# Audio tower: one attend block moved between the next batch's score rows, odd features stacked, the tail in pairs of batches

### Which function is being tuned?

```python
# x (8, 750, 80)
g = x[:, idx, :].reshape(8, 746, 400)          # 5 neighbouring frames
y = relu(einsum('blk,ok->blo', g, W) + b)      # (8, 746, 128)
h = (y - mean(y, (0, 1))) * rsqrt(var(y, (0, 1)) + 1e-5) * gamma + beta

z = layernorm(h)
w = softmax(einsum('btk,bsk->bts', z, z), axis=2)    # (8, 746, 746)
h = h + einsum('bts,bsk->btk', w, z)

ll, lh, hl, hh = haar_dwt2(layernorm(h))
f = gelu(interp(ll, 128) @ fc1_w.T + fc1_b) @ fc2_w.T + fc2_b
out = h + haar_idwt2(f, lh, hl, hh)
```

### What was edited?

Three edits. In the context stage, parity 0 has no product of its own for the left-over features of "high by high": of those 96 rows 64 carry weights, and their high part and their low part are stacked in one 128-row operand (`xb_both`, against `w_both`, the high weights twice), so one product does both. ScalarE writes the upper half of the operand, VectorE the lower half, and ScalarE copies the weights twice at the start. In the same stage the readiness of the 128-row part gets a semaphore of its own for every batch, and the transposes of batch 1's inputs stand after the second group of batch 0's parity 0. In attention, the sixth attend of a batch (from batch 1 on) stands between the next batch's first and second row of scores, and the exponentials of row 0 wait only for its first block. In the tail the order on TensorE and VectorE takes batches in pairs.

```diff
--- before.py
+++ after.py
@@ -38,6 +38,7 @@
+HB = 2 * PB
@@ -80,6 +81,7 @@
+        w_both = sb("w_both", [P, C], F32R)
@@ -90,6 +92,7 @@
         xa_lo = [sb(f"xa_lo{u}", [P, NPX + 1], F32R) for u in range(2)]
         xb_hi = [sb(f"xb_hi{u}", [SPAN * PB, NPE], F32R) for u in range(2)]
         xb_lo = [sb(f"xb_lo{u}", [SPAN * PB, NPE], F32R) for u in range(2)]
+        xb_both = [sb(f"xb_both{u}", [P, NPE], F32R) for u in range(2)]
         y = sb("y", [C, (B - 1) * T + TPAD])
         bn = sb("bn", [C, 2 * B + 1, 6])
         bn_part = sb("bn_part", [C, 2])
@@ -185,9 +188,10 @@
+        w_both_ok = sem("w_both_ok")
-        xa0_tr, xa0_hi_ok = sem("xa0_tr"), sem("xa0_hi_ok")
+        xa_tr, xa_hi_ok = sem("xa_tr"), sem("xa_hi_ok")
@@ -225,6 +229,7 @@
+        e0_free = sem("e0_free")
@@ -348,6 +353,7 @@
                 pool.memset(xa_lo[u][:, NPX:NPX + 1].bitcast(FP32), 0.0)
                 pool.memset(xb_hi[u][:, NP:NPE].bitcast(FP32), 0.0)
                 pool.memset(xb_lo[u][:, NP:NPE].bitcast(FP32), 0.0)
+                pool.memset(xb_both[u][:, NP:NPE].bitcast(FP32), 0.0)
             pool.memset(y[:, B * T:], 0.0)
             pool.memset(zt[:, :, :, NPE:], 0.0)
             pool.memset(e[:, :, T:], 1.0)
@@ -439,8 +445,7 @@
                 for j in range(NB):
                     last = nc.tensor.transpose(xa_ps[:, P * j:P * j + XROWS[j]], xin[u][0:XROWS[j], j, 0:P],
                                                ident[0:XROWS[j], 0:XROWS[j]])
-                if isinstance(b, int) and b == 0:
-                    last.then_inc(xa0_tr, 1)
+                last.then_inc(xa_tr, 1)
                 for j in range(NB):
                     last = nc.tensor.transpose(xb_ps[:, P * j:P * j + ROWS[j]], xin[u][0:ROWS[j], j, P:XW],
                                                ident[0:ROWS[j], 0:ROWS[j]])
@@ -452,29 +457,36 @@
                 for par in range(2):
                     if not (isinstance(b, int) and b == 0):
                         pe.wait_ge(y_ok, 2 * b - 1 + par)
-                    k = 0
+                    k, count = 0, 3 * (SPAN + 1) - (par == 0)
                     for w, (xa, xb), ready in ((w_hi, (xa_hi, xb_hi), x_hi_ok), (w_hi, (xa_lo, xb_lo), x_lo_ok),
                                                (w_lo, (xa_hi, xb_hi), None)):
                         first = isinstance(b, int) and b == 0 and par == 0 and k == 0
                         if par == 0 and ready is not None and not first:
                             pe.wait_ge(ready, b + 1)
+                        if par == 0 and ready is None and isinstance(b, int) and b == 0:
+                            pe.wait_ge(x_hi_ok, 1)
                         if ready is None and isinstance(b, int) and b == 0:
                             pe.wait_ge(w_lo_ok, par + 1)
                         for s in range(SPAN + 1):
                             if s < SPAN:
                                 lhs, rhs = w[:, par, s, :], xa[u][:, s:s + NPE]
+                            elif par == 0 and xa is xa_lo:
+                                lhs, rhs = w_both[:, :], xb_both[u][:, :]
+                                if isinstance(b, int) and b == 0:
+                                    pe.wait_ge(w_both_ok, 2)
+                            elif par == 0 and w is w_hi:
+                                continue
                             else:
-                                if first:
-                                    pe.wait_ge(x_hi_ok, 1)
                                 lhs, rhs = w[0:SPAN * PB, par, s, :], xb[u][:, :]
                             last = nc.tensor.matmul(y_ps[:, par, 0:NPE], lhs, rhs,
-                                                    start=(k == 0), stop=(k == 3 * (SPAN + 1) - 1))
+                                                    start=(k == 0), stop=(k == count - 1))
                             k += 1
                         if first:
                             transpose_w(1)
+                        elif par == 0 and w is w_hi and isinstance(b, int) and b == 0:
+                            transpose_x(1, 1, 0)
                     last.then_inc(y_mm, 1)
                     if par == 0 and isinstance(b, int) and b == 0:
-                        transpose_x(1, 1, 0)
                         pe.wait_ge(w_hi_ok, 2)
 
             pe.wait_ge(warm_ok, 1)
@@ -485,7 +497,7 @@
             transpose_w(0)
             transpose_x(0, 0, 0)
             pe.wait_ge(w_hi_ok, 1)
-            pe.wait_ge(xa0_hi_ok, 1)
+            pe.wait_ge(xa_hi_ok, 1)
             pe.wait_ge(cleared, 4)
             context_products(0, 0)
             with pe.Fori(0, B // 2 - 1) as i:
@@ -634,6 +646,8 @@
                     last = nc.tensor.matmul(o_ps[0:cols, par, j * (C + 1):(j + 1) * (C + 1)],
                                             e[0:rows, k, tile_cols(i):tile_cols(i) + cols],
                                             z[zu][0:rows, k, :], start=(k == 0), stop=(k == NT - 1))
+                    if mirrored and i == NT - 1 and k == 0:
+                        last.then_inc(e0_free, 1)
                 if j == NB - 1:
                     last.then_inc(o_mm, 1)
 
@@ -679,13 +693,14 @@
                         transpose_h(b + 1, 0, H_SPLIT)
                     if i == 3:
                         transpose_h(b + 1, H_SPLIT, NT)
-                for i in range(NT):
+                for i in range(NT if b == 0 else NT - 1):
                     attend(b, u, i, mirrored=False)
 
             def attention(b, u, last=False):
 
                 pe.wait_ge(zt_in, 32 * b)
                 upper_scores(b, 0)
+                attend(b - 1, 1 - u, NT - 1)
                 upper_scores(b, 1)
                 mirror(b, 0)
                 upper_scores(b, 2)
@@ -709,7 +724,7 @@
                     pe.wait_ge(ll_t_ok, b)
                     transpose_ll(b - 1, ll_ps)
                     hidden(1)
-                attend(b, u, 5)
+                    attend(b, u, NT - 1)
 
             start_attention()
             early_attention(0, 0)
@@ -742,26 +757,26 @@
 
 
             project(0, 0)
+            project(1, 1)
             hidden(2)
-            project(1, 1)
             transpose_change(0, 0)
+            transpose_change(1, 1)
             hidden(3)
             project(2, 0)
-            transpose_change(1, 1)
+            project(3, 1)
             hidden(4)
-            project(3, 1)
             transpose_change(2, 0)
+            transpose_change(3, 1)
             hidden(5)
             project(4, 0)
-            transpose_change(3, 1)
-            hidden(6)
+            project(5, 1)
             pe.wait_ge(change_ok, 4)
             transpose_ll(B - 1, ll_last_ps)
-            project(5, 1)
+            hidden(6)
             transpose_change(4, 0)
-            project(6, 0)
             pe.wait_ge(ll_last_ok, 1)
             transpose_change(5, 1)
+            project(6, 0)
             hidden(7)
             transpose_change(6, 0)
             project(7, 1)
@@ -786,14 +801,15 @@
 
             def frames_hi(b, u):
                 if isinstance(b, int) and b == 0:
-                    act.wait_ge(xa0_tr, 1)
-                    nc.scalar.activation(xa_hi[u][:, 0:NPX], xa_ps, ACT.Copy).then_inc(xa0_hi_ok, 1)
-                    act.wait_ge(x_tr, 1)
+                    act.wait_ge(xa_tr, 1)
+                    nc.scalar.activation(xa_hi[u][:, 0:NPX], xa_ps, ACT.Copy).then_inc(xa_hi_ok, 1)
                 else:
-                    act.wait_ge(x_tr, b + 1)
+                    act.wait_ge(xa_tr, b + 1)
                     if not (isinstance(b, int) and b == 1):
                         act.wait_ge(y_mm, 2 * b - 2)
-                    nc.scalar.activation(xa_hi[u][:, 0:NPX], xa_ps, ACT.Copy)
+                    nc.scalar.activation(xa_hi[u][:, 0:NPX], xa_ps, ACT.Copy).then_inc(xa_hi_ok, 1)
+                act.wait_ge(x_tr, b + 1)
+                nc.scalar.activation(xb_both[u][0:HB, 0:NP], xb_ps[0:HB, :], ACT.Copy)
                 nc.scalar.activation(xb_hi[u][:, 0:NP], xb_ps, ACT.Copy).then_inc(x_hi_ok, 1)
 
             def relu(b):
@@ -804,6 +820,10 @@
 
             weights_hi(0)
             frames_hi(0, 0)
+            act.wait_ge(w_hi_ok, 1)
+            for at in (0, HB):
+                nc.scalar.activation(w_both[at:at + HB, :], w_hi[0:HB, 0, SPAN, :].bitcast(FP32), ACT.Copy)\
+                  .then_inc(w_both_ok, 1)
             weights_hi(1)
             frames_hi(1, 1)
             act.wait_ge(bias_in, 16)
@@ -847,7 +867,9 @@
 
 
                 act.wait_ge(s_mm, NT * b + i + 1)
-                if i == 0 and not (isinstance(b, int) and b == 0):
+                if i == 0 and b >= 2:
+                    act.wait_ge(e0_free, b - 1)
+                if i == (1 if b >= 2 else 0) and b > 0:
                     act.wait_ge(o_mm, 2 * b)
                 if b < 2:
                     nc.scalar.activation(e[:, i, 0:T].rearrange("p (a n) -> p a n", a=2), s_bufs[i % 2],
@@ -992,13 +1014,11 @@
```

(22 more changed lines are left out.)

### Where does the old version spend its time?

One profiled execution on the slowest core, in us unless ns is written; L12 is line 12 of the kernel. 1 busy time (PEld: TensorE's weight loads), 2 busy tenths in 40 slices (PEclk: granted clock), 3 DMA queues, 4 the chain that ended last, 5 costly groups with the idle time before them and its releaser, 6 DMA issues.

```text
span 199.1 us, 4226 instructions
## 1 busy us (share of the span) xinstructions
PE 189.9 (95%) x1390; PEld 161.0 (81%) x1390; DVE 129.9 (65%) x462; ACT 121.7 (61%) x246; POOL 42.7 (21%) x63
## 2 busy tenths in 40 slices
PE   7999999998899999999999999999999999999991
PEld 2899999995458968978979799799799799666651
DVE  1464444445726387999897877978946606669893
ACT  3454444425776686876779578376584779679430
POOL 2000000001322339244381552422020200020000
PEclk9999999999999999999999999999999999999999
DMA  5563530000000440535507134004006000004436
GB/s 148 123 159 64 118 79 13 0 0 2 2 3 0 79 79 3 101 61 59 102 15 116 30 73 86 0 0 79 3 8 74 0 3 0 0 5 152 136 123 203
DMA packets 34217, 11.46 MB, mean 58 GB/s; under 512 B 27129, under 2 KB 34137, under 8 KB 34201
## 3 DMA queue, kind: packets, MB, share of 16 engines
q1 hardware_dynamic: 33510, 10.61, 25.4%
q10 hardware_dynamic: 690, 0.65, 1.0%
HBM read 3.48 MB, written 3.06 MB: 33 GB/s over the span
## 4 chain that ended last, share of the span: by engine, by line
PE 71%; DVE 12%; ACT 5%; POOL 4%; issue 4%; DMA 1%; DVEq 1%; SPq 0%; POOLq 0%; ACTq 0%
PE bank L634 22%; PE bank L470 17%; PE bank L612 5%; PE bank L666 4%; PE bank L653 3%; DVE z L1144 2%; ACT e L856 2%; PE bank L654 2%; PE bank L423 2%; PE bank L597 2%; PE bank L595 2%; PE bank L596 2%; POOL h_halves L385 2%; DMA ht_halves<-h_halves 1%; PE bank L440 1%
## 5 line engine op out<-in xcount | busy, mean ns | idle before, releaser
L634 PE MATMUL bank<-z,e 128*128 128x129 f32 (+3 forms) x576 | 69.7, 274 | 0.0
L634 PEld LDWEIGHTS bank<-z,e 128*128 128x128 f32 (+3 forms) x576 | 67.0, 188 | 0.2
L856 ACT ACTIVATE e<-bank,shift_c 128x746 f32<-128x746 f32 (+5 forms) x36 | 21.7, 619 | 19.9 <-PE bank L597 19.9
L802 ACT ACTIVATE y<-bank,bias_c 128x373 f32 (+1 forms) x16 | 9.1, 572 | 20.0 <-PE bank L470 20.0
L932 ACT ACTIVATE g<-bank,fc_bias 128x374 f32<-128x374 f32 x32 | 15.7, 578 | 8.3 <-PE bank L654 8.3
L1008 DVE BATCH_NORM_STATS2 bn<-y (+1 forms) x16 | 8.8, 548 | 17.1 <-ACT y L802 17.1
L880 ACT ACTIVATE n<-h,ln_off,ln_rstd 128x128 f32<-128x128 f32 x48 | 19.8, 485 | 0.0
L405 POOL TENSOR_TENSOR ln_rstd<-ln_var,minus_half 128x6 f32<-128x6 f32 x8 | 10.7, 1337 | 37.8 <-DVE ln_mean L1107 37.8
L612 PE MATMUL bank<-ident,e 128*128 128x128 f32 (+3 forms) x90 | 15.1, 276 | 1.6 <-ACT e L856 1.3
L865 ACT ACTIVATE e<-bank 128x640 f32<-128x640 f32 (+4 forms) x30 | 14.4, 482 | 2.7 <-PE bank L612 2.7
L597 PE MATMUL bank<-zt 128*128 128x373 f16 (+2 forms) x54 | 15.4, 286 | 0.0
(11 more groups left out here) (154 smaller groups left out, 364.5 us busy)
## 6 DMA issues: line engine op xcount, KB each, us to landing
out<-r SPq DMA_DIRECT2D x7, 256.0 KB
xin<-in_x SPq DMA_DIRECT2D x8, 160.0 KB
out<-r SPq DMA_DIRECT2D x7, 117.0 KB
xin<-in_x SPq DMA_DIRECT2D x8, 74.4 KB
xin<-in_x SPq DMA_DIRECT2D x16, 32.0 KB
fc_rows<-in_L_ffn_fc_w SPq DMA_DIRECT2D x1, 256.0 KB, 3.1
out<-r ACTq DMA_DIRECT2D x1, 256.0 KB
xin<-in_x SPq DMA_DIRECT2D x8, 29.2 KB
```

Of the source, the lines that this page charges most:

```text
L634: last = nc.tensor.matmul(o_ps[0:cols, par, j * (C + 1):(j + 1) * (C + 1)], e[0:rows, k, tile_cols(i):tile_cols(i) + cols], z[zu][0:rows, ...
L856: nc.scalar.activation(e[:, i, tile_cols(i):T], s_flat[i % 2][:, upper(i)], ACT.Exp, bias=shift_c[:, :]).then_inc(e_ok, 1)
```

### How fast was the old version?

| what | value |
|---|---|
| time, median of 3 runs (lowest to highest) | 201.49 us (201.04 to 201.57) |
| time of the profiled execution | 200.85 us |
| span of the profiled execution | 199.1 us |
| granted TensorE clock, mean | 0.998 |
| PE busy | 189.9 us (95%), 1390 matmuls |
| VectorE busy | 129.9 us (65%) |
| ScalarE busy | 121.7 us (61%) |
| GpSimd busy | 42.7 us (21%) |
| share of PE in the chain that ended last | 71% |
| attend products (L634) | 69.7 us |
| context products (L470), those with high inputs and high weights on 128 rows | 11.5 us |

### What was predicted before the run?

TensorE, busy for 95% of the span, was taken to bound all three places. Gains of 0.7 us (context), 1.4 (attention) and 0 (tail), 2.1 less a little for a new wait, gave 199.5 us, range 198.4 to 200.8.

### What happened to the run time?

Change in run time: -1.2%.

The changed kernel took 198.79 us in the median of four executions (198.2 to 200.26), the kernel before 201.43 us; the ratio is 0.9884, with a 95% interval of 0.9858 to 0.9911. Ten more executions of it, taken later, gave 200.05 us (198.41 to 200.58) beside 201.18 us for the kernel before, a ratio of 0.9935 (0.9911 to 0.9958). Both say faster, by 1.3 to 2.3 us. Executions of the changed kernel differ by 2.1 and 2.2 us within a set, those of the kernel before by 0.5 to 1.0 us, and the reason for that belongs to the result.

The account below looks back on a forecast made before the run.

Parts of the forecast that it names:

- The context stage: Context stage: eight products fewer save 1.4 us, one wait for batch 0's low inputs costs 0.7 us; net gain 0.7 us.
- The first mirror's gap: Attention: of a 0.35 us gap before each first mirror, 0.2 to 0.3 us returns in each of six batches, 1.4 us.
- The new wait of the fourth mirror copy: Attention: this copy now queues behind a later split of z, taking the gain from 2.1 to 2.0 us.
- The transfers of z's transposes: Attention: VectorE's second residual half comes 1.4 us later but hides, since z's transposes landed over 1.5 us before use.
- The prediction's own route to a slower kernel: Attention and tail: late z's transposes cost five batches 0.7 us each, paired tail stalls on GELUs: 202.5 us; slower 0.03.
- The tail: Tail: the same products in another order, with almost no wait to close, gain 0.

### Why the total was right and two of its terms were not

**Main cause.** The kernel is faster by 1.3 to 2.3 us, and 1.5 us of that come from two parts: eight context products less, and fewer separate blocks of project products in the tail. With both and without the attention's part the kernel took 199.49 us, a ratio of 0.9925. The attention's part (the sixth attend moved behind the next batch's first scores) closes gaps worth 1.8 to 2.1 us and gives most or all of it back in waits for the DMA transposes of z, which the scores read: with scores that need no transfer the kernel took 198.13 us, the changed kernel beside it 200.05.

**The context stage: right in both terms.** The prediction was 1.4 us for eight products of 0.17 us, less a single wait of 0.7 us in batch 0, as one pass on ScalarE and one on VectorE come ahead of the low inputs. The two passes took 0.48 and 0.54 us, and the wait was 0.62 us. With this part alone the kernel took 200.53 us where the kernel before took 201.42, 0.8 us less with an interval of 0.4 to 1.2, and in its trace batch 0's first score products started 0.77 us earlier, 0.68 us if counted from the first context product. In the later batches the added passes are hidden, as forecast: no other wait of TensorE for inputs appears.

**The first mirror's gap: right in kind, sized too small.** The prediction took 0.35 us per batch for the gap and let only 0.2 to 0.3 come back, 1.4 us in all, since the second mirror waits for ScalarE too. From first mirror to first mirror it is 13.38 us against 13.70, 0.32 us less, and with waits for transfers taken off, attention is 1.9 to 2.1 us shorter over six batches. The second mirror now starts 0.07 us later than TensorE could (last score product at 141.70, mirror at 141.93, distance 0.16) and that is all that it takes back. The gain hangs on the early release of the exponentials: when they waited for the whole attend, the kernel took 202.1 us, more than before the change. In its profile the distance from first mirror to first mirror was 13.78 us, so that nothing was gained there, and the wait of 1.45 us for batch 2's transfer had come on top. The new wait of the fourth mirror copy, for which the prediction took 0.1 us off, shows in no view of waits.

**The transfers of z's transposes: this step failed.** The prediction said that they landed over 1.5 us before use and that this hides a VectorE chain 1.4 us later. The first half was read from one place and is so for three of the seven batches. In the kernel before, the second transfer of batch 6 was issued at 135.4 us, landed at 138.3, and the scores came at 139.90, 1.6 us later; batches 4 and 5 are alike. But batch 7 had 0.9 us, batch 3 0.8 us (0.1 and 0.3 in two other profiles of the old attention), and batch 2 had 0.05: issued at 81.5, landed at 84.28, scores at 84.33.

Then the change uses this slack from the side that the prediction had not priced. The scores of a batch come earlier by one attend, 1.33 us. The transfers do not come later: from the first mirror to the issue of the second transfer it is 7.2 us before (128.28 to 135.44) and after (126.83 to 134.01), so the delay that the prediction feared is not there. What follows is a wait in every profile with batch 1's attend moved, at batch 2, of 1.09 to 1.45 us; with that one attend put back it was 0.16. Batches 4 to 6 keep 0.3 us, batches 3 and 7 nothing, and where a transfer is late a further 0.2 to 0.7 us is waited (at batches 3 and 7, once at batch 4). In all it is 1.1 to 2.0 us in a profile. The prediction's own route to a slower kernel named this wait, at 0.7 us for each of five batches.

A transfer is late in two ways: it takes longer to land (z's up to 4.5 us instead of 2.8), or longer to issue (up to 2.6 us instead of 1.2 to 1.4), and then the next in the queue starts late. The records of all ten traces show when: of 240 transfers (z's transposes and h's), 59 landed after more than 3.0 us or took more than 1.4 us to issue, and each of the 59 had a load of instructions of 8 or 16 KB in progress or starting within the 2.6 us after its issue, against 27 of the other 181. In the kernel before, such a load falls on batch 7's transfers (view of DMA, 147.5 to 152 us), which landed in 3.6 and 4.2 us and still came 0.9 us before the scores:

```profile
q8 instruction: 1, 0.02, 1.3%
issues: line engine op xcount, KB each, median us to landing
zt<-z_split SPq DMA_TRANSPOSE x2, 3.9
```

In the changed kernel the scores have no such slack there. Its executions scatter over 2.2 us, those of the two kernels with the old attention over 1.0 and 1.2 us, and its first profile, with 1.1 us of waits, was one of the better executions. That the scatter comes from these waits fits and is not shown, since only a profiled execution shows its waits; the first context product alone starts anywhere between 6.4 and 7.3 us.

The Trainium skill, page "DMA: Bandwidth & Descriptors", section "Queues, rings and completion order", says that each DMA engine goes round the queues that have work, a packet at a time. That would let one packet of a load hold up one engine's share of a transfer. The traces agree as far as they go: over the last 0.6 us of the late transfer above the core's DMA moved 9 to 16 GB/s where some 215 is usual, as if a single engine of the 16 were still at it. That the loads cause the delay is read from when they fall; no run moved them.

**The tail: sized at nothing, worth 0.8 us.** The prediction argued that the same products in another order, with hardly a wait to close, cost the same. They do not. A project alone takes 1.41 us and each further one in a row 1.25, so a separate block costs 0.16 us; the last product before a project takes 0.26 us instead of 0.17 when it is a hidden one, and three transposes 0.42 instead of 0.25. Part of the last difference is given back by the next product; 0.09 us is lost ahead of a project either way. None of this is a wait in the profile, since TensorE counts as busy. With eight separate project blocks the tail took 21.76 us from the first project to the last, with five 20.97. With the projects in pairs and two pairs of transposes split it took 20.99, so the transposes' pairing gave nothing. The rival, that the GELUs and VectorE's additions come earlier relative to TensorE, falls too: with the rest of the change in place and the tail's old order it took 21.76 us, and neither order has a wait for them between the first project and the last. VectorE's new order was not tried by itself.

The Trainium skill, page "TensorEngine Tiling (Array Packing)", section "Key Properties", states that changing the tiling mode drains TensorE. The traces agree in place and direction: in the tail the project is the only product with a 64-column operand (128*64 in its rows, against 128*128 around it), and the time is lost at its borders, 0.79 us for three blocks. The records of the single products show how such a block works: its eight products start in four pairs, the two of a pair 5 to 8 ns apart and the pairs 0.31 to 0.37 us apart, so two of them run side by side. At the ends of a block this takes longer: 0.36 us from the first pair to the second and 0.41 from the last pair to what follows, where 0.31 lie between pairs. The border between transposes and hidden products has no price in sum: six transposes and the hidden product behind them take 0.83 us, which is six times the transposes' distance of 0.109 us and once that of a hidden product, 0.17. The hidden products differ from the projects in number format too, but the transposes, at whose border with a project it is also lost, do not. That the drain is the mechanism was not shown by itself.

**The sum.** Forecast were 0.7 us for the context stage, 1.4 for attention and 0 for the tail, with 0.1 off for a new wait: 199.5 us. Measured were 0.8, between minus 0.2 and 0.8, and 0.8 us. The attention's overestimate and the tail's underestimate cancel. The total came out inside the range by that luck, not because each reason was right.

### What carries over to other kernels?

When work is moved from ahead of a consumer to behind it, the slack of everything else that this consumer waits for shrinks by the length of the moved work. Add up both ends, when the data land and when they are asked for, for every repetition of the loop and not for one that looks typical (here 1.6 us in the middle and 0.05 us at the first), and compare what is left with the latest landing in the trace and not with the usual one.

Count the borders between kinds of matmul as well as the matmuls: read the distance from start to start at a border and inside a block. The view of waits shows nothing there.

When a block is moved in front of work that overwrites its inputs, release the inputs piece by piece; with the full wait left in place the same reordering here gained nothing at the mirrors, kept its wait for the transfer, and the kernel was slower than before.

### What did the runs show of the hardware that was not expected?

- A block of products with a 64-column operand costs time at its ends, without any idle time in the profile: 1.41 us for one block and 2.66 for two in a row, so 0.16 us more when it stands alone, and 0.09 us ahead of it. The hidden product behind it takes 0.28 us where 0.17 is usual.
- Products with a 64-column operand that write the two halves of the output in turn start in pairs, 5 to 8 ns apart in the kernel before, and so run side by side.
- A DMA transpose of z takes 2.8 us from issue to landing in most cases and up to 4.5 us when a load of instructions falls on it. Its issue is longer beside a load too: in the changed kernel's second profile the pair of transposes of h ahead of z's in the same queue took 3.77 us to issue instead of 2.54, with a 16 KB load of 1.74 us over it, and the scores behind waited 0.67 us.
